# Gating interleaved with the experts, and the bias after them, in a transformer layer on 8 cores

### What is the reference?

```python
x = _layernorm(x + attention(x))
logits = einsum('bsd,ed->bse', x, gate_w) + gate_b
# only the two largest of the 8 logits are kept, the others become -inf
gate_score = softmax(logits)
expert_out = einsum('bsd,edo->bseo', x, expert_w) + expert_b
out = einsum('bseo,bse->bso', expert_out, gate_score)
x = _layernorm(x + out)
```

### Which lines change?

The gates are no longer a loop of their own: gate 0 to 15 is added to the program one by one, each ahead of a tile of the first two experts of group 0. The first expert's first accumulate becomes a plain product into `acc`, and the bias tiles move from ahead of each group's experts to behind them, where they are added to `acc`. The accumulate of a group's first expert, not the bias matmul, waits for the LayerNorm of the group before to have read `acc`.

```diff
-                    for tc in range(NTC):
+                    gate_mark = {}
+                    def sched_gate(tc):
...
+                        gate_mark[tc] = p.cur(s4g)
...
+                    gates_todo = list(range(NTC))
...
                     for grp in range(2):
                         tcs = list(range(grp * 8, grp * 8 + 8))
-                        for tc in tcs:
...
-                            wt = [(s4wl, gT_done),
-                                  (s4c, slot_free[tc % 3])]
-                            if grp > 0:
-                                wt.append((s4s2, 8 * (grp - 1) + sl + 1))
-                            p.add("tensor", mk_bias(), waits=wt, inc=s4t)
-                            p.add("vector",
-                                  (lambda tc=tc, sl=sl:
-                                   lambda e: e.tensor_copy(
-                                       acc[:, sl * D:(sl + 1) * D],
-                                       ep_ps[tc % 3][:, :]))(),
-                                  waits=[(s4t, p.cur(s4t))], inc=s4c)
-                            slot_free[tc % 3] = p.cur(s4c)
                         for e_i in range(E):
                             eli = grp * E + e_i
                             if eli == 0:
                                 sched_loads(0)
                             split_mark = smarks[eli]
                             for (ti, tc) in enumerate(tcs):
+                                if gates_todo and eli < 4:
+                                    sched_gate(gates_todo.pop(0))
...
+                                wt_c = [(s4t, p.cur(s4t))]
+                                if e_i == 0:
+                                    wt_c.append((s4g, gate_mark[tc]))
+                                    if grp > 0:
+                                        wt_c.append(
+                                            (s4s2, 8 * (grp - 1) + sl + 1))
+                                    p.add("vector",
...
+                                           lambda e: e.tensor_scalar(
+                                               acc[:, sl * D:(sl + 1) * D],
+                                               ep_ps[pb][:, :],
+                                               g_all[:, tc * 8 + e_i:
+                                                     tc * 8 + e_i + 1],
+                                               None, op0=ALU.mult))(),
+                                          waits=wt_c, inc=s4c)
...
                                 slot_free[pb] = p.cur(s4c)
                                 if ti == 0:
                                     marks[eli] = None
                                     if eli + 1 < len(order):
                                         sched_loads(eli + 1)
                             marks[eli] = p.cur(s4t)
+                        for tc in tcs:
...
+                            p.add("tensor", mk_bias(),
+                                  waits=[(s4wl, p.cur(s4wl)),
+                                         (s4c, slot_free[pb])], inc=s4t)
+                            p.add("vector",
...
+                                   lambda e: e.tensor_add(
+                                       acc[:, sl * D:(sl + 1) * D],
+                                       ep_ps[pb][:, :],
+                                       acc[:, sl * D:(sl + 1) * D]))(),
+                                  waits=[(s4t, p.cur(s4t))], inc=s4c)
+                            slot_free[pb] = p.cur(s4c)
                         experts_done = p.cur(s4c)
```

More of the change, by code:

```diff
@@ L1144, in build @@
                               waits=[(s4wh, p.cur(s4wh))], inc=s4wl)
-                    gT_done = p.cur(s4wl)
                     order = [(g, e) for g in range(2) for e in range(E)]
@@ L1186, in sched_loads @@
                         smarks[eli] = p.cur(s4wl)
-                    ln2_done = {}
                     for grp in range(2):
                         tcs = list(range(grp * 8, grp * 8 + 8))
-                        for tc in tcs:
[L1192 to L1211, removed]
-                            wt = [(s4wl, gT_done),
-                                  (s4c, slot_free[tc % 3])]
-                            if grp > 0:
-                                wt.append((s4s2, 8 * (grp - 1) + sl + 1))
-                            p.add("tensor", mk_bias(), waits=wt, inc=s4t)
-                            p.add("vector",
-                                  (lambda tc=tc, sl=sl:
-                                   lambda e: e.tensor_copy(
-                                       acc[:, sl * D:(sl + 1) * D],
-                                       ep_ps[tc % 3][:, :]))(),
-                                  waits=[(s4t, p.cur(s4t))], inc=s4c)
-                            slot_free[tc % 3] = p.cur(s4c)
                         for e_i in range(E):
@@ new lines, in build @@
+                                if e_i == 0:
[4 more added lines that the diff above has]
+                                    p.add("vector",
+                                          (lambda tc=tc, pb=pb, sl=sl,
+                                                  e_i=e_i:
+                                           lambda e: e.tensor_scalar(
[5 more added lines that the diff above has]
+                                          waits=wt_c, inc=s4c)
+                                else:
+                                    p.add("vector",
+                                          (lambda tc=tc, pb=pb, sl=sl,
+                                                  e_i=e_i:
+                                           lambda e: e.scalar_tensor_tensor(
+                                               acc[:, sl * D:(sl + 1) * D],
+                                               ep_ps[pb][:, :],
+                                               g_all[:, tc * 8 + e_i:
+                                                     tc * 8 + e_i + 1],
+                                               acc[:, sl * D:(sl + 1) * D],
+                                               op0=ALU.mult,
+                                               op1=ALU.add))(),
+                                          waits=wt_c, inc=s4c)
@@ L1286, in build, with mk_bias, f @@
                             marks[eli] = p.cur(s4t)
+                        for tc in tcs:
+                            sl = tc % 8
+                            pb = tc % 3
+                            def mk_bias(tc=tc, pb=pb):
+                                def f(e):
+                                    last = None
+                                    for ot in range(2):
+                                        ops = [(gT_h, eb_h), (gT_h, eb_l),
+                                               (gT_l, eb_h)]
+                                        for (pi, (a, b)) in enumerate(ops):
+                                            last = e.matmul(
+                                                ep_ps[pb][:, ot * 512:
+                                                          ot * 512 + 512],
+                                                a[0:8, tc * 128:
+                                                  (tc + 1) * 128],
+                                                b[0:8, ot * 512:
+                                                  ot * 512 + 512],
+                                                start=(pi == 0),
+                                                stop=(pi == 2))
+                                    return last
+                                return f
+                            p.add("tensor", mk_bias(),
+                                  waits=[(s4wl, p.cur(s4wl)),
+                                         (s4c, slot_free[pb])], inc=s4t)
+                            p.add("vector",
+                                  (lambda tc=tc, pb=pb, sl=sl:
+                                   lambda e: e.tensor_add(
+                                       acc[:, sl * D:(sl + 1) * D],
+                                       ep_ps[pb][:, :],
+                                       acc[:, sl * D:(sl + 1) * D]))(),
+                                  waits=[(s4t, p.cur(s4t))], inc=s4c)
+                            slot_free[pb] = p.cur(s4c)
                         experts_done = p.cur(s4c)
@@ L1345, in build @@
                                   waits=[(s4st, p.cur(s4st))], inc=s4ri)
-                            wt_o = [(s4ri, p.cur(s4ri))]
                             p.add("vector",
@@ L1351, in build @@
                                       op0=ALU.subtract, op1=ALU.mult))(),
-                                  waits=wt_o, inc=s4o)
+                                  waits=[(s4ri, p.cur(s4ri))], inc=s4o)
                             p.dma("sync",
@@ L1358, in build @@
                                   waits=[(s4o, p.cur(s4o))], inc=s4od[pb])
-                        ln2_done[grp] = p.cur(s4s2)
                     final_od = (p.cur(s4od[0]), p.cur(s4od[1]))
```

### Where does the old version spend its time?

How to read it: one execution, slowest core, us unless ns; L and a number is a source line. 1 busy time by engine, 2 the same in 40 slices (tenths; PEclk the granted TensorE clock), 3 DMA queues, 4 the chain that set the end, 5 groups by cost and what they waited for, 6 DMA issues and landing times. The chain is left out here.

```text
span 6776.5 us, 71619 instructions; the slowest of 8 cores (6764.2 to 6776.5 us)
## 1 busy us (share of the span) xinstructions
PE 5781.7 (85%) x25512; PEld 2574.4 (38%) x25512; DVE 3085.5 (46%) x3484; ACT 1646.7 (24%) x2639; POOL 361.4 (5%) x588
## 2 busy tenths in 40 slices
PE   4999996964889988889988888998683999869993
PEld 1444442422334433334433333433242444324441
DVE  2221222223666666666666667676553222222221
ACT  2222222221333333333333333333221111010000
POOL 1111111210000000000000000000000000000001
PEclk9999998987999999999999999999795999979997
DMA  3252253211000000000000000000121111121111
GB/s 103 47 70 62 48 75 67 63 34 38 14 16 16 19 21 21 19 10 16 18 21 21 21 10 16 16 21 1 41 85 42 55 51 56 38 68 50 50 44 47
DMA packets 70757, 259.81 MB, mean 38 GB/s; under 512 B 11266, under 2 KB 11394, under 8 KB 67282
## 3 DMA queue, kind: packets, MB, share of 16 engines
q0 software_dynamic: 43392, 140.81, 8.7%
q1 hardware_dynamic: 27026, 114.43, 5.7%
HBM read 183.24 MB, written 71.96 MB: 38 GB/s over the span
## 5 line engine op out<-in xcount | busy, mean ns | idle before, releaser
L647 PE MATMUL scp<-q,k 97*128 97x512 bf16 x6144 | 1453.4, 387 | 138.8 <-DMA v<-vscr 137.7
L664 ACT ACTIVATE p<-scp 128x1024 f32<-128x1024 f32 x1024 | 1048.5, 1024 | 2138.0 <-PE scp L647 2131.7
L622 PE MATMUL avp<-p2h,v 128*65 128x512 bf16 x4096 | 1348.3, 391 | 174.5 <-DVE p2l L677 174.5
L677 DVE TENSOR_TENSOR p2l<-p,p2h 128x2048 bf16<-128x2048 f32 x512 | 1173.8, 2293 | 53.4
L673 DVE CAST p2h<-p 128x2048 bf16<-128x2048 f32 x512 | 628.0, 1227 | 956.8 <-ACT p L664 956.5
L647 PEld LDWEIGHTS scp<-q,k 97*128 97x128 bf16 x6144 | 608.9, 99 | 920.3 <-issue 235.6
L622 PE MATMUL avp<-p2l,v 128*65 128x512 bf16 x2048 | 802.9, 392 | 0.0
L1256 PE MATMUL epp<-ewh,at_h 128*128 128x512 bf16 x2048 | 777.9, 380 | 27.1 <-DVE ewl L1180 27.1
L1256 PE MATMUL epp<-ewl,at_h 128*128 128x512 bf16 x2048 | 777.7, 380 | 0.0
L1256 PE MATMUL epp<-ewh,at_l 128*128 128x512 bf16 x2048 | 777.5, 380 | 0.0
L622 PEld LDWEIGHTS avp<-p2h,v 128*65 128x65 bf16 x4096 | 465.9, 114 | 754.7 <-issue 393.6
(11 more groups left out here) (162 smaller groups left out, 4180.5 us busy)
## 6 DMA issues: line engine op xcount, KB each, us to landing
wst<-ew POOLq DMA_DIRECT2D x128, 512.0 KB, 4.3
k<-kscr SPq DMA_DIRECT2D x16, 1552.0 KB
v<-vscr SPq DMA_DIRECT2D x16, 1040.0 KB
xt<-x_kv SPq DMA_DIRECT2D x32, 512.0 KB, 18.0
kscr<-ev POOLq DMA_DIRECT2D x128, 128.0 KB, 2.6
q<-qscr SPq DMA_DIRECT2D x16, 776.0 KB
vscr<-vst_h POOLq DMA_DIRECT2D x8, 1040.0 KB, 15.8
vscr<-vst_l POOLq DMA_DIRECT2D x8, 1040.0 KB, 31.1
```

Of the source, the lines that this page charges most:

```text
L622: last = e.matmul(av_ps[qt][0:65, :], v2[pb][:, va * VL + kc * 65: va * VL + kc * 65 + 65], b[:, qt * 512:qt * 512 + 512], start=(kc == 0 ...
L647: last = e.matmul(sps[:, qi * 512:qi * 512 + 512], k2[pb][0:97, ka * S + kc * 128: ka * S + kc * 128 + 128], q2[pb][0:97, qa * SQ + qt * 5 ...
L664: lambda e: e.activation(p32[pp][:, half * 1024: half * 1024 + 1024], sps[:, :], AF.Exp, scale=SCALE))(),
L677: (lambda pp=pp: lambda e: e.tensor_sub(p_l[pp][:, :], p32[pp][:, :], p_h[pp][:, :]))(),
```

### What were the times without the change?

| | before |
|---|---|
| time, median of 3 runs | 6922.55 us (6778.95 to 7124.11) |
| the profiled execution's own time | 6778.02 us |
| its span, slowest core | 6776.5 us (cores: 6764.2 to 6776.5) |
| mean granted TensorE clock, every core | 0.908 |
| PE busy | 5781.7 us (85%) |
| DVE busy | 3085.5 us (46%) |
| ACT busy | 1646.7 us (24%) |
| from 5082 us on: expert matmuls in the chain that ended last | 74.7% of the stretch from 5000 us |

### Faster or slower?

The kernel now needs 1.0% more time.

The changed kernel is a little slower: the ratio of its time to that of the kernel before is 1.0102, with a 95% interval of 1.0078 to 1.0126, which is some 70 us on 6778 us.

A forecast was written before the change was run, and what follows sets the result against it. The prediction took TensorE's expert matmuls, two gapless blocks of 665 us, to bound the time where the change acts. Its terms, -96 + 74 + 62 + 14 + 22 - 25 = +51 us on 6778 us, gave 6830 us, range 6775 to 6930.

The forecast's parts named there:

- the base: The time of the kernel before, taken as 6778 us, to which the forecast added its sum of +51 us.
- experts start earlier: Front of the stage: the first split needs only the gate weights, so experts start near 5131, not 5227: minus 96 us.
- gates 1 and 9, behind the next expert's splits: On VectorE these gates stand behind 8 splits, so each stalls TensorE 26 + 5 us: plus 62 us.
- the other gates: On TensorE's queue each gate's transpose waits for VectorE's chain ahead of its expert tile: 14 of some 5.3 us, plus 74 us.
- half-clock restarts: TensorE's clock restarts at half after idle: plus 4 us for gates 1 and 9, perhaps 10 over the others.
- bias on the path, both groups: Bias tiles between each group's experts and LayerNorm, about half of 20.65 us at full clock: plus 11 us twice.
- between the groups: Three tiles of 10.4 us run under the LayerNorm; expert 9's splits hold the second accumulate; 25 of 31 us stay: minus 25.
- The stronger fear: Idle ahead of all 16 gated tiles halves their clock: 166 us more, about 6980 us; slower by over 2%: chance 0.10.

### Why was the prediction right in its parts and wrong in its size?

The prediction said: 6830 us, that is 51 us over the kernel before (6778 us), in a range of 6775 to 6930 us, and most likely within 2%. The direction and the class held, but the rise was some 70 us: the ratio is 1.0102 (1.0078 to 1.0126), and the median span of undisturbed cores went from 6768.1 to 6842.3 us, 74 us.

**The main cause** of the slower time is that each gate's transpose stands on TensorE's queue ahead of an expert tile and waits there for a gate that VectorE has not computed. The gaps that this leaves between the first group's expert tiles are some 132 us together, 116.3 us of them waiting, and the clock loses about 27 us more at their ends; against that stand 95.7 us that the experts start earlier. With all gates put ahead of the experts again, and nothing else, the loss was gone (ratio to before 0.9979, 0.9961 to 0.9997). With the gates left interleaved, the transposes moved to later tiles and the splits (the making of the low parts of the next weights on VectorE) spread over the tiles, it turned into a gain: cores at 6689.6 us against 6768.1 us before.

**What failed** are two steps. One is a term of the sum, TensorE's clock. The tiles' starts at half clock were put at 14 us and the bias tiles at 22 us, as at full clock; they cost about 27 and 33 us, 24 us more together, and that accounts for the difference between the +51 us of the forecast and the +73 us that the terms come to. The other is the base: the prediction took one execution, 6778.02 us, for the time of the kernel before, and its range has no term for how far executions of one kernel lie apart. Three executions known beforehand lay between 6778.95 and 7124.11 us. Ten of the kernel before have a median of 7071.34 us and ten of the changed kernel one of 7191.59 us, outside the range; the lowest of the changed kernel, 6848.63 us, lies in it.

Term by term:

| term | predicted, us | measured, us | read from |
|---|---|---|---|
| experts start earlier | -96 | -95.7 | 145.1 us from the stage's first rows to the first expert matmul before, 49.4 us after |
| gates 1 and 9, behind the next expert's splits | +62 | +62.2 | gaps of 31.5 and 30.7 us |
| the other gates | +74 (14 of 5.3) | +70 (13 of 5.4) | gaps with the splits spread, one behind each gate |
| half-clock restarts | +14 | about +27 | 15 gated tiles of that same run, 182.8 us instead of 155.9 us |
| bias on the path, both groups | +22 | +33 | 16.1 + 16.7 us; 17.2 + 16.6 us with the gates ahead of the experts |
| between the groups | -25 | -24 (cores: -23 to -28) | all gates ahead of the experts |
| sum | +51 | about +73 | spans of undisturbed cores: +71 to +74 |

- **Right: the front.** That the first weights no longer wait for 16 gates and 8 bias tiles was worth 95.7 us, the 96 us of the forecast.
- **Right: the gates are not hidden.** A gate cost the path 5.25 us when it stood by itself before, and costs 5.4 us now; between two tiles it is still a serial chain that TensorE waits out. The count was off by one: gate 0 had been counted in the front already.
- **Right: the burst of splits.** Gates 1 and 9 were expected to stand behind the 8 splits of the next expert on VectorE's queue, and did. Spreading these, one behind each gate, took 53 to 57 us off the cores' spans. The Trainium skill, "TensorE: Matmul & The Clock Gate", Part 1, says that ScalarE and VectorE are strictly first in, first out, and that TensorE's queue may pull weight loads ahead of matmuls in flight. The trace agrees on VectorE: gate 1's first copy ran at 5165.18 us, right after the last split, though its logits were ready some 26 us before. On TensorE the rows show no expert weight load passing the waiting transpose: the first one ran at 5168.95 us, after the transpose's matmul had begun at 5168.86 us, and while it was still running.
- **Wrong in size: the clock's restarts.** The forecast gave 4 us to the restarts after the two long stalls and "perhaps 10" to all others, though one restart after a long idle had cost the kernel before a mean clock of 0.87 over its first 13 us, some 1.7 us. Every gated tile paid that: 1.8 us in each, about 27 us in all, even after a gap of 5.3 us. The stronger fear, that the idle would drop the clock for the whole of all 16 tiles (+166 us), came true for a part of each tile: the clock was at 0.50, which is 1.2 GHz, for the first 3.3 us of a tile and back at 2.4 GHz for the rest. The Trainium skill, "TensorE: Matmul & The Clock Gate", Part 1, has two states and calls throttled the default, released by activity; in these tiles the trace agrees on the two levels, 0.50 and 1.00.
- **Wrong in size: the bias "at about half of 20.65 us if the clock stays full".** It did not stay full. Each bias stretch took 16 to 17 us instead of 11: the clock fell to 0.50 some 3 us into it (windows in the last section).
- **Right: between the groups.** Three tiles were expected to run under the LayerNorm and some of that to be lost to expert 9's splits; with all gates ahead of the experts, four tiles of 10.39 us were done at the restart, for a stop 17.9 us longer, a gain of 23.7 us.

What stays open is what moving the transposes alone would give, with the splits left in a burst; no run shows it.

### What carries over to other kernels?

Work added between the tiles of the bounding engine is hidden only if that engine never waits for it: look not at how little time it takes of TensorE (some 0.8 us a gate here) but at which instruction on TensorE's own queue waits for the other engines, and move that one behind the tiles that don't need it. Every engine that such work passes through has a queue too, and a burst on it (here 8 splits of the next weights, 26 us) delays all that is added behind. Where work that waits in one place is cut into pieces between tiles, count the restart of the clock once for each piece (1.8 us here). And before a range is set, look how far executions of the unchanged kernel lie apart.

### What did the runs show of the hardware that was not expected?

With a gap of 5.3 us ahead of a tile, in which TensorE was busy for 0.93 us, the clock fell, and it fell late: the window of the gap reads 0.99, and the half clock lies in the first 3.3 us of the dense tile behind it. With the transposes moved, and no gap, it stayed at 1.00.

TensorE's clock also fell while TensorE was busy nearly all the time. The windows of the kernel with all gates ahead of the experts, core 2, from the end of the first group's experts through its bias tiles (stretch, length, busy of PE, PEld, DVE, ACT, POOL, granted clock, DMA share, GB/s):

```profile
5864.00:5866.30 2.30, 2.23 (x10) 0.68 (x8) 1.28 (x1) 0.00 (x0) 0.00 (x0) 1.00 0.00 0
5866.30:5869.00 2.70, 2.63 (x12) 1.15 (x13) 2.30 (x2) 0.00 (x0) 0.00 (x0) 0.96 0.00 0
5869.00:5872.00 3.00, 3.00 (x8) 1.02 (x7) 1.39 (x3) 0.00 (x0) 0.00 (x0) 0.50 0.00 0
5872.00:5876.00 4.00, 4.00 (x11) 1.36 (x10) 2.44 (x2) 0.00 (x0) 0.00 (x0) 0.50 0.00 0
```

The bias matmuls stream 512 columns each through 8 rows (8x128 weights), with hardly any idle between them (TensorE is busy for 2.63 of 2.70 us before the fall), and yet the clock is at 0.50 some 4 us after the last 128-row matmul and stays there. In the kernel before, all 48 ran at 0.50, in 20.65 us, as the window of that stretch shows:

```profile
5179.00:5200.00 21.00, 20.63 (x48) 6.85 (x48) 8.80 (x8) 1.74 (x2) 0.00 (x0) 0.50 0.00 1
```

Why the clock falls under these matmuls is not shown here.
